# Group 0's loads among the last stores of P, its x statistics in the first stage, three 112-partition steps on ScalarE

### What does this kernel compute?

```python
h = relu(layernorm(x))
e = relu(concat([h[src], h[dst], edge_attr]) @ re_w1 + re_b1)
effects = e @ re_w2 + re_b2
agg = segment_sum(effects, dst, num_segments=12500)
out = x + relu(concat([h, agg]) @ ea_w1 + ea_b1) @ ea_w2 + ea_b2
```

### What does the change do?

The queue of SyncE now stops its first-stage stores of P after quad 20, waits for the flag and takes its branch; there it loads group 0 (window of `hT_all`, receivers, features), and issues the last five stores of P with four zero tiles in between. The receivers' buffer and the normalised quads swap places. Group 0's x statistics move from behind the first stage into quads 14 to 20 on VectorE. Subtracting each group's first receiver, and the two steps that turn the receivers into rows, move from VectorE to ScalarE. TensorE waits for the last copy of P behind group 0's first transposes, and the flag is computed two quads earlier.

```diff
@@ -69,6 +69,7 @@
...
+    DECIDED = 20
...
@@ -197,9 +199,9 @@
         e_in = sb("e_in", [L, 2, TG, D])
 
         of_stage1 = e_in[:, :, :, :].rearrange("p b t d -> p (b t d)")
-        spread = of_stage1[:, 2 * QUAD * D:2 * QUAD * D + GE]
+        spread = of_stage1[:, 0:GE]
         recv = spread.bitcast(i32)
-        h_quad = of_stage1[:, 0:2 * QUAD * D].rearrange("p (b t d) -> p b t d", b=2, t=QUAD)
+        h_quad = of_stage1[:, GE:GE + 2 * QUAD * D].rearrange("p (b t d) -> p b t d", b=2, t=QUAD)
         row = sb("row", [L, 2, GE], bf16)
         col = sb("col", [L, 2, TG])
         idx = sb("idx", [L, 4, TG], i32)
@@ -441,7 +443,7 @@
...
-                for q in range(NQ):
+                for q in range(DECIDED):
...
@@ -463,25 +465,39 @@
                         windows[key] = sp.value_load(begins[0:1, bass.ds(g.i, 1)], min_val=0, max_val=N - 1)
                     return windows[key]
 
...
+                def load_hTw(g, node):
...
+                def load_row(g):
...
+                def load_features(g):
...
+                def load_col(g):
...
+                def load_group(g):
+                    load_hTw(g, window(g))
+                    load_row(g)
+                    load_features(g)
+                    load_col(g)
...
@@ -527,7 +543,7 @@
                         sp.dma_start(end_x[:, i, :], x[end_node[i]:end_node[i] + L, :]).then_inc(s.end_const_in, 16)
 
                 def group_step(g):
-                    if g.within(NG):
+                    if g.within(NG) and not (g.turn is None and g.k == 0):
...
@@ -554,12 +570,20 @@
                         store_out(t.back(1))
 
                 def windowed():
+                    sp.wait_ge(s.begins_in, 32)
+                    sp.wait_ge(s.hT_ok, 2)
+                    load_hTw(Step(0), window(Step(0)))
                     sp.wait_ge(s.local_st, 32)
+                    load_row(Step(0))
+                    load_col(Step(0))
+                    sp.wait_ge(s.range_ok, 1)
+                    load_features(Step(0))
+                    sp.wait_ge(s.zeroed, 1)
+                    for q in range(DECIDED, NQ):
+                        store_P(Step(q))
+                        if q < DECIDED + 4:
+                            zero_tile(Step(q - DECIDED))
                     sp.wait_ge(s.hT_ok, NQ)
-                    sp.wait_ge(s.zeroed, 1)
-                    sp.wait_ge(s.begins_in, 32)
-                    for t in range(4):
-                        zero_tile(Step(t))
                     run(sp, 2, lambda g: (load_window(Step(0), window(Step(0)), [Step(t) for t in range(3)]) if g.k == 1 else None, group_step(g)))
                     loops = [(a - 2, b - 2) for a, b in GROUP_LOOPS]
                     run(sp, NSTEP + 1 - 2, lambda g: group_step(g.back(-2)), 4, loops)
@@ -741,6 +767,9 @@
                         take_P(q - 1)
                     if q + 3 < NQ:
                         take_std(q + 3)
+                    if q == 2:
+                        act.wait_ge(s.less_ok, 1)
+                        nc.scalar.activation(local[0:NG, :], recv[0:NG, :], ACT.Identity, bias=less_first[0:NG, 0:1]).then_inc(s.local_ok, 1)
                     if q == 4:
                         act.wait_ge(s.local_ok, 1)
                         nc.scalar.activation(spread[0:NG, :], local[0:NG, :], ACT.Abs, bias=middle[0:NG, 0:1]).then_inc(s.spread_ok, 1)
@@ -749,6 +778,13 @@
                         q0 = (NG - 1) // 32 * 32
                         nc.scalar.activation(local[q0:NG, 0:OVER], local[q0:NG, 0:OVER], ACT.Identity, bias=fill_col[q0:NG, 0:1],
                                              scale=keep_col[q0:NG, 0:1]).then_inc(s.tail_masked, 1)
+                    if q in (5, 7):
+                        half = (q - 5) // 2
+                        act.wait_ge(s.tail_masked, 1)
+                        tiles = slice(half * TG // 2 * L, (half + 1) * TG // 2 * L)
+                        nc.scalar.copy(local_row[0:NG, tiles].rearrange("g (t p) -> g p t", p=L),
+                                       local[0:NG, :].rearrange("g (p t) -> g p t", t=TG)[:, :, half * TG // 2:(half + 1) * TG // 2]
+                                       ).then_inc(s.row_ok, 1)
                     if q == 8:
                         act.wait_ge(s.b1_in, 32)
                         act.wait_ge(s.c2_in, 32)
@@ -897,7 +933,7 @@
                     nc.vector.tensor_scalar(first[0:NG, :], recv[0:NG, 0:1], keep_col[0:NG, 0:1], last_col[0:NG, 0:1],
                                             ALU.mult, ALU.add).then_inc(s.first_ok, 1)
                     dve.wait_ge(s.first_ok, 2)
-                    nc.vector.tensor_scalar(local[0:NG, :], recv[0:NG, :], first[0:NG, 0:1], None, ALU.subtract).then_inc(s.local_ok, 1)
+                    nc.vector.tensor_scalar(less_first[0:NG, :], first[0:NG, :], -1.0, None, ALU.mult).then_inc(s.less_ok, 1)
                     dve.wait_ge(s.consts, 8)
                     nc.vector.tensor_tensor(lead[0:NG, :], first[0:NG, :], pace[0:NG, :], ALU.subtract).then_inc(s.lead_ok, 1)
 
...
@@ -914,13 +950,6 @@
                     nc.vector.tensor_scalar(outside[0:NG, 2:3], lead[0:NG, :], float((AHEAD - 1) * L), None, ALU.is_gt).then_inc(s.outside_ok, 1)
                     dve.wait_ge(s.outside_ok, 3)
                     nc.vector.tensor_reduce(faults[:, :], outside[:, :], AX, ALU.add).then_inc(s.faults_ok, 1)
-
-                def turn_rows(half):
-                    dve.wait_ge(s.tail_masked, 1)
-                    tiles = slice(half * TG // 2 * L, (half + 1) * TG // 2 * L)
-                    nc.vector.tensor_copy(local_row[0:NG, tiles].rearrange("g (t p) -> g p t", p=L),
-                                          local[0:NG, :].rearrange("g (p t) -> g p t", t=TG)[:, :, half * TG // 2:(half + 1) * TG // 2]
-                                          ).then_inc(s.row_ok, 1)
 
                 def take_flag():
                     dve.wait_ge(s.flag_ps, 1)
...
@@ -966,8 +995,31 @@
                                                     ALU.subtract, ALU.mult)
...
-                stage0 = {3: count_locals, 5: take_most, 6: find_faults,
-                          8: lambda: turn_rows(0), 10: lambda: turn_rows(1), 13: split_w1c, 20: take_flag}
+                stage0 = {1: count_locals, 6: take_most, 7: find_faults, 13: split_w1c, 16: take_flag}
...
-                take_x_stats(0, range(TG))
+                    if 14 <= q < 14 + PAIRS:
+                        take_x_stats(0, (2 * (q - 14), 2 * (q - 14) + 1))
+
                 invert_x_std(0)
...
@@ -1211,7 +1240,7 @@
                     transpose_h(q)
                     if q >= 1:
                         make_P(q - 1)
-                    if q == 16:
+                    if q == 14:
 
                         pe.wait_ge(s.faults_ok, 1)
                         nc.tensor.matmul(flag_bank, ones[:, :], faults[:, :], start=True, stop=True).then_inc(s.flag_ps, 1)
@@ -1223,7 +1252,6 @@
                 pe.wait_ge(s.wlo_ok, 1)
                 pe.wait_ge(s.fills, 2)
                 pe.wait_ge(s.hT_ok, NQ)
-                pe.wait_ge(s.P_ok, 2 * NQ)
 
                 def make_Q(g):
 
@@ -1367,6 +1395,7 @@
                     pe.wait_ge(s.x_fill, 1)
                     make_Q(Step(0))
                     transpose_features(Step(0))
+                    pe.wait_ge(s.P_ok, 2 * NQ)
                     run(pe, NU + 2, edge_step, UNROLL, EDGE_LOOPS)
                     pe.wait_ge(s.oh_ok, NU - 1)
                     pe.wait_ge(s.end_S_in, 32)
```

More of the change, by code:

```diff
@@ L183, in bass_gnn_preln_layer_kernel @@
         first = early(1)
+        less_first = early(1)
         lead = early(1)
@@ L251, in bass_gnn_preln_layer_kernel @@
         o_out = sb("o_out", [L, 2, D])
-        names = """c2_in w1a_in b1_in weights_in ident0 consts zeroed dst_in first_ok lead_ok local_ok spread_ok range_ok outside_ok
+        names = """c2_in w1a_in b1_in weights_in ident0 consts zeroed dst_in first_ok less_ok lead_ok local_ok spread_ok range_ok outside_ok
             faults_ok flag_ps flag_ok tail_masked tail_cols row_ok local_st x_pad x_fill x_rest_in x_in0 x_in1 x_in2 x_in3 x_tile0 x_tile1 xs_ok xa_ok xd_ok xr_ok xn_ok hsT_ok iota_again whi_ok wlo_ok picks bias_hi bias_lo fills begins_in
@@ L464, in window @@
                     return windows[key]
-                def load_group(g):
+                def load_hTw(g, node):
                     b = g.k % 2
-                    node = window(g)
                     if g.least(2):
@@ L472, in load_group @@
                     sp.dma_start(hTw[:, b, :], hT_all[:, bass.ds(node, WIN)]).then_inc(hTw_sem[b], 16)
+                def load_row(g):
+                    b = g.k % 2
                     if g.least(2):
@@ L1008, in normalise_x @@
                     h.then_inc(s.xn_ok, 1)
-                take_x_stats(0, range(TG))
+                stage0 = {1: count_locals, 6: take_most, 7: find_faults, 13: split_w1c, 16: take_flag}
+                for q in range(3):
```

(15 more changed lines are left out.)

### Where does the old version spend its time?

How to read it: one execution, slowest core, us unless ns; L and a number is a source line. 1 busy time by engine, 2 the same in 40 slices (tenths; PEclk the granted TensorE clock), 3 DMA queues, 4 the chain that set the end, 5 groups by cost and what they waited for, 6 DMA issues and landing times.

```text
span 1987.4 us, 58480 instructions
## 1 busy us (share of the span) xinstructions
PE 1911.9 (96%) x15358; PEld 1852.2 (93%) x15358; DVE 1756.0 (88%) x4096; ACT 1521.5 (77%) x3781; POOL 1489.3 (75%) x1588
## 2 busy tenths in 40 slices
PE   5689998899999999999999999999999999999999
PEld 4589998899999999999999999999999999999999
DVE  8669988879998989789999997999999989999988
ACT  5568876678887877778888877888888768888776
POOL 7777777777777777777777777777777777777775
PEclk9999999999999999999999999999999999999999
DMA  9977776667777777777777777777777767777775
GB/s 280 289 234 225 229 229 201 213 206 239 237 236 228 233 234 229 217 228 238 234 234 233 233 233 223 235 233 233 233 235 235 233 202 236 239 234 239 238 232 152
DMA packets 274683, 458.38 MB, mean 231 GB/s; under 512 B 74741, under 2 KB 196514, under 8 KB 274578
## 3 DMA queue, kind: packets, MB, share of 16 engines
q1 hardware_dynamic: 199562, 255.95, 41.1%
q0 software_dynamic: 74144, 201.03, 34.7%
q10 hardware_dynamic: 872, 0.17, 0.1%
HBM read 398.94 MB, written 50.70 MB: 226 GB/s over the span
## 4 chain that ended last, share of the span: by engine, by line
PE 69%; DMA 10%; DVE 8%; issue 5%; POOL 4%; SPq 2%; ACT 1%; DVEq 0%; POOLq 0%; ACTq 0%
PE bank L1299 8%; PE bank L1332 7%; PE bank L1302 7%; PE bank L1300 7%; PE bank L1303 7%; PE bank L1301 7%; PE bank L1333 7%; PE bank L1276 6%; DMA e_in<-in_edge_attr 6%; POOL area L669 4%; PE bank L1231 2%; PE bank L1260 2%; PE bank L1264 2%; PE bank L1259 2%; PE bank L1247 2%
## 5 line engine op out<-in xcount | busy, mean ns | idle before, releaser
L669 POOL DMA_INDIRECT area<-P_dram,idx x1498 | 1417.4, 946 | 458.4 <-issue 403.5
L822 ACT ACTIVATE hhi<-bank 128x512 fp32r<-128x512 f32 x784 | 473.4, 604 | 292.3 <-DVE bank L1056 180.8
L1056 DVE TENSOR_TENSOR bank<-bank,area 128x512 f32<-128x512 f32 x749 | 518.5, 692 | 34.7 <-DMA area<-P_dram,idx 16.8
L1087 DVE SCALAR_TENSOR_TENSOR hlo<-bank,hhi 128x512 fp32r<-128x512 f32 x784 | 537.6, 686 | 11.2 <-ACT hhi L822 0.9
L1299 PE MATMUL bank<-whi,ehi 128*128 128x256 f32 x1568 | 512.2, 327 | 8.6 <-DVE hlo L1087 8.5
L1067 DVE TENSOR_TENSOR elo<-bank,ehi 128x256 fp32r<-128x256 f32 x784 | 329.5, 420 | 145.1 <-ACT ehi L816 127.6
L1332 PE MATMUL bank<-hhi,oh 128*128 128x258 f32 x1568 | 450.2, 308 | 0.3 <-DVE hlo L1087 0.3
L1302 PE MATMUL bank<-Qhi,ohT 128*128 128x256 f32 x1568 | 443.1, 283 | 0.0
L1303 PE MATMUL bank<-Qlo,ohT 128*128 128x256 f32 x1568 | 442.7, 282 | 0.0
L1300 PE MATMUL bank<-wlo,ehi 128*128 128x256 f32 x1568 | 442.4, 282 | 0.0
L1301 PE MATMUL bank<-whi,elo 128*128 128x256 f32 x1568 | 442.2, 282 | 0.0
(11 more groups left out here) (127 smaller groups left out, 2425.6 us busy)
## 6 DMA issues: line engine op xcount, KB each, us to landing
e_in<-in_edge_attr SPq DMA_DIRECT2D x112, 896.0 KB
row<-local_row_dram SPq DMA_DIRECT2D x112, 448.0 KB, 5.1
area<-P_dram,idx POOLq DMA_INDIRECT x1498
sums_dram<-zeros SPq DMA_DIRECT2D x116, 129.0 KB
win<-sums_dram SPq DMA_DIRECT2D x112, 129.0 KB
sums_dram<-win_out SPq DMA_DIRECT2D x111, 129.0 KB
P_dram<-area SPq DMA_DIRECT2D x25, 512.0 KB, 5.0
S_in<-sums_dram SPq DMA_DIRECT2D x95, 129.0 KB
```

The lines of the kernel that those rows point to most:

```text
L669: nc.gpsimd.indirect_dma_start(out=P_in[:, b, t, :], out_offset=None, in_=P_dram[:, :], in_offset=bass.IndirectOffsetOnAxis(ap=idx[:, g.k ...
L822: nc.scalar.activation(hhi[:, v.k % 2, :, 0:HID], pre[v.k % 2], ACT.Relu).then_inc(s.hi_ok, 1)
L1056: nc.vector.tensor_tensor(pre[b], pre[b], P_in[:, g.k % 2, 2 * at:2 * at + 2, :], ALU.add).then_inc(s.pre_ok, 1)
L1087: nc.vector.scalar_tensor_tensor(hlo[:, b, :, 0:HID], pre[b], 0.0, hhi[:, b, :, 0:HID].bitcast(f32), ALU.max, ALU.subtract).then_inc(s.lo_ ...
```

### How long did it take before?

| what | value |
|---|---|
| median of 3 runs (lowest to highest) | 1991.97 us (1990.85 to 1992.31) |
| the profiled execution: time, span of the core | 1989.2 us, 1987.4 us |
| TensorE matmul busy | 1911.9 us (96% of the span) |
| VectorE busy | 1756.0 us (88%) |
| ScalarE busy | 1521.5 us (77%) |
| GpSimd busy | 1489.3 us (75%) |
| gathers of P: count, busy, mean of one, idle before them | 1498, 1417.4 us, 946 ns, 458.4 us |
| gathers of x: count, busy, mean of one | 70, 69.8 us, 997 ns |
| a store of P (512 KB): median from issue to landing | 5.0 us |
| chain that ended last: TensorE, DMA, VectorE, issue, GpSimd | 69%, 10%, 8%, 5%, 4% |

### What did the forecast say?

The prediction took saturated GpSimd, whose last gather sets the end, as the bound: 12 to 15 us gained at the start, given back before group 18, leaving -1 to -2 us; 1990.8 us forecast, range 1986.5 to 1995.5.

### Did it help?

New time over old: 1.0025, so close to no change.

The changed kernel takes 1997.91 us (median of 18 runs, 1995.42 to 2002.01), the kernel before 1993.23 us on the same chips (18 runs, 1989.44 to 1997.44). The ratio is 1.0025, 95% interval [1.0017, 1.0032]: slower by about 4.7 us. The profiled execution took 2002.01 us with a span of 2000.2 us, the longest of its 18 runs, while the one of before, 1989.2 us, is shorter than any of the 18 above. The two traces therefore show the same thing larger than the medians do: 12.8 us apart instead of 4.7.

What follows compares the result with a forecast made beforehand.

Steps and rivals of the forecast that it cites:

- GpSimd is saturated: GpSimd issues 1,568 gathers, 1.254 us each without a break, so the end was not expected to move with TensorE's start.
- TensorE's earlier start: Between the stages, TensorE begins at about 89 to 92 us, not 104.1; 12 to 15 us of idle time go.
- GpSimd's first gather of P stays at 95.0 us: At the stage boundary, the first gather of P follows at 95.02 us, one interval after the last gather of x.
- VectorE's relief: VectorE, losing three 112-partition steps, makes up for most of a 5 us delay of P's stores from added DMA traffic.
- The sum: -12 to -15 us at the start, given back before group 18, leaving -1 to -2 us.
- the way to the other side: P's stores land 5 us after 95.0, every gather shifts, about 1997 us; slower by over 0.2% had chance 0.18.
- the shared DMA: Stores of P share the DMA with 1.4 MB of group 0 and the zero tiles, possibly landing 5 us after 95.0.
- VectorE loses three steps to ScalarE: VectorE loses three 112-partition steps and gains the statistics in slots where it waits for x; ScalarE is not full there.

### Why was the prediction wrong?

The main cause of the measured 4.7 us: group 0's loads, put ahead of the last five stores of P on the same queue, make those stores land late, and GpSimd, which issues gathers back to back from the first microseconds to the end, cannot start on P before the last of them has landed. With the five stores of P issued ahead of group 0's loads, and all else as changed but for the four zero tiles, which went behind the loads, the ratio to the kernel before fell from 1.0025 to 1.0000 [0.9991, 1.0009]; with the loads left ahead and only the zero tiles put behind the stores it was 1.0020 [1.0011, 1.0029].

- *GpSimd is saturated, so TensorE's earlier start, 12 to 15 us, is given back.* Right, though the lead was smaller: 7.9 us at TensorE's first pair of features and 4.3 at its third. Eight additional gathers of x that nothing reads made the kernel before 1.0051 [1.0036, 1.0067] times as long, for 10 us of GpSimd. In the profiled executions of all eight kernels here, from the first gather of P to the last took 1872.6 to 1874.7 us, whether the first was at 95.0 or at 105.9. With group 0's loads ahead of the stores and the zero tiles behind them, TensorE was 9.5 us ahead of before at its second pair of features, and the kernel took 3.3 us longer.
- *GpSimd's first gather of P stays at 95.0 us, since VectorE's relief makes up for most of the additional traffic.* This is the step that failed. The sum had no term for it; stores that land 5 us late were only named as the way to the other side, at about 1997 us, which is near the measured 1997.9. In the profiled execution the gather came at 105.5. The store of quad 20, queued behind 1.3 MB of group 0, was issued 3.0 us after its data was ready and landed 9.45 us after that (median of its kind 5.6; the last five before, 3.0 to 3.8). With four output buffers, ScalarE's last copy of P then stood still for 6.07 us, and the last store was issued at 98.9, where before ScalarE's last copy had ended by 89. The prediction named the shared DMA, but not the copy that waits for a store's buffer.
- *VectorE loses three steps to ScalarE, which is not full there.* True for VectorE, but with them ScalarE was full (9.93 of the 10 us from 40 to 50, 6.77 before), and the first stage did not get shorter. A turn of the receivers into rows takes ScalarE 4.18 us, VectorE 2.14, and the last load of x was issued 6.8 us later than before (2.6 to 6.8 in the five traces with the steps on ScalarE); with the steps back on VectorE, 0.8 us later. So the relief that the failed step counted on did not come. None of this decides the end: with those steps back alone the ratio was 1.0037 [1.0023, 1.0051], and with only the queue's order put back 1.0002 [0.9993, 1.0011].

The Trainium skill, DMA: Bandwidth & Descriptors, section "Queues, rings and completion order", says that each DMA engine takes the descriptors of a queue in ring order. This case's traces agree: the store behind the features landed in 9.45 us, and with group 0's loads behind the stores the last store, issued at 92.2 us, landed 4.6 us later. They do not tell the order in the ring from a mere sharing of the DMA.

Open: how much the four zero tiles add (1.0025 with them between the stores, 1.0020 with them behind), how much of the lateness of quad 20's store is its late issue and how much its slow landing, which no run separates, and why the time behind the last gather is 17.8 us in one profile and up to 22.0 in another. The profiled executions of the kernels before and after differ by 12.8 us, the medians by 4.7; the traces give the mechanism, the medians its price. In the trace of before the last store had landed 2.2 us ahead of the first gather of P; with the queue's order taken back, and also with the stores first, that gather waits for the store and comes at 97.7 us, at the same median time. So the price of a late gather cannot be read off the two traces alone.

### What carries over to other kernels?

Count an engine's instructions times their interval before trusting its busy share: GpSimd was 75% busy and had no idle time but about 0.30 us between gathers, so here what made its first gather of P late made the kernel late. Before a load is put ahead of a store on one queue, follow who waits for the store's landing and how many buffers stand in between; here a store that took 9.45 us to land, 3.2 before, stopped the copy four quads later. When an idle gap is closed, ask first whether the engine with the gap is the one that ends last.

### What did the runs show of the hardware?

- GpSimd's gathers of 128 rows came at 1.25 us (about 0.95 busy, 0.30 between) in both stages, whether the rows were of x (512 bytes) or of P (1,024 bytes).
- The strided turn of 112 x 896 elements from f32 to bf16 took ScalarE 4.18 us, against 2.14 us on VectorE; a contiguous step of 112 x 1792 from int32 to f32, twice the elements, took ScalarE 1.78 us.
